# The expert products of a fused two-layer kernel kept in PSUM on VectorE, and its quantised tail written as int32

**Profiler page.** One profiled execution on the slowest core, in us unless ns is written; L12 is line 12 of the kernel. 1 busy time (PEld: TensorE's weight loads), 2 busy tenths in 40 slices (PEclk: granted clock), 3 DMA queues, 4 the chain that ended last, 5 costly groups with the idle time before them and its releaser, 6 DMA issues.

```text
span 384.9 us, 5568 instructions
## 1 busy us (share of the span) xinstructions
PE 308.3 (80%) x1516; PEld 219.2 (57%) x1516; DVE 305.4 (79%) x712; ACT 211.0 (55%) x395; POOL 137.9 (36%) x99
## 2 busy tenths in 40 slices
PE   4879699996899950896999999999999994692016
PEld 4546455653899720644777777777777772440016
DVE  4768857656799599696999999999999985559982
ACT  3221477783480367825665665665666553359930
POOL 5000458000120002002677777667777766000030
PEclk9966559998565885588999999999999999888558
DMA  5700000005000011001986677766777600000001
GB/s 140 200 1 2 0 0 2 3 3 187 32 1 2 0 35 48 0 2 51 230 184 169 164 167 162 155 150 163 170 162 163 146 2 0 0 0 0 1 0 56
DMA packets 34084, 28.42 MB, mean 74 GB/s; under 512 B 20419, under 2 KB 29647, under 8 KB 33936
## 3 DMA queue, kind: packets, MB, share of 16 engines
q1 hardware_dynamic: 34064, 28.19, 30.4%
HBM read 27.39 MB, written 0.79 MB: 73 GB/s over the span
## 4 chain that ended last, share of the span: by engine, by line
DVE 36%; PE 27%; issue 13%; POOL 12%; ACT 9%; POOLq 1%; DMA 1%; DVEq 0%; ACTq 0%
POOL SQ L413 12%; DVE SQ L1524 6%; ACT qkT L987 5%; PE PS L543 3%; DVE pmax L1646 3%; PE PS L496 2%; PE PS L515 2%; PE PS L702 2%; PE PS L530 2%; PE PS L816 2%; PE PS L801 2%; DVE qkT L1606 2%; PE PS L475 1%; DVE BIG L1494 1%; PE PS L593 1%
## 5 line engine op out<-in xcount | busy, mean ns | idle before, releaser
L413 POOL TENSOR_TENSOR SQ<-SQ,BIG 128x512 f32<-128x512 f32 x64 | 100.5, 1589 | 73.0 <-DVE SQ L1524 41.7
L702 PE MATMUL PS<-hTs,wsplit 128*128 128x512 f32 x384 | 99.2, 394 | 0.0
L702 PEld LDWEIGHTS PS<-hTs,wsplit 128*128 128x128 f32 x384 | 71.9, 188 | 18.2 <-issue 1.6
L1606 DVE TENSOR_TENSOR qkT<-SQ,qkT 128x512 fp32r<-128x512 f32 x64 | 67.0, 1046 | 15.4 <-ACT qkT L987 15.4
L980 ACT ACTIVATE SQ<-PS 128x512 f32<-128x512 f32 (+1 forms) x66 | 39.5, 598 | 56.9 <-PE PS L702 50.2
L702 PE MATMUL PS<-qkT,wsplit 128*128 128x512 f32 x192 | 58.5, 413 | 5.6 <-DVE qkT L1606 4.3
L702 PEld LDWEIGHTS PS<-qkT,wsplit 128*128 128x128 f32 x192 | 33.4, 188 | 25.4 <-DVE qkT L1606 20.0
L1524 DVE TENSOR_TENSOR SQ<-SQ,PS 128x512 f32<-128x512 f32 (+1 forms) x66 | 44.6, 675 | 0.1
L987 ACT ACTIVATE qkT<-SQ 128x512 fp32r<-128x512 f32 x64 | 40.2, 628 | 5.3 <-POOL SQ L413 3.5
L903 ACT ACTIVATE pexp<-PS 128x1024 f32<-128x1024 f32 x32 | 31.0, 1021 | 12.4 <-PE PS L530 12.3
L1614 DVE TENSOR_TENSOR wsplit<-BIG,wsplit 128x384 fp32r<-128x384 f32 x30 | 31.0, 1033 | 0.0
(11 more groups left out here) (334 smaller groups left out, 523.5 us busy)
## 6 DMA issues: line engine op xcount, KB each, us to landing
BIG<-cw_dram SPq DMA_DIRECT2D x60, 256.0 KB, 3.9
BIG<-in_L_cond_W_dram SPq DMA_DIRECT2D x1, 2048.0 KB, 8.5
BIG<-in_L_ffn_We_gate_dram SPq DMA_DIRECT2D x32, 64.0 KB, 3.3
BIG<-in_L_ffn_We_up_dram SPq DMA_DIRECT2D x32, 64.0 KB, 3.0
BIG<-in_L_ffn_We_down_dram SPq DMA_DIRECT2D x32, 64.0 KB, 2.9
xt<-in_x_dram SPq DMA_DIRECT2D x1, 512.0 KB, 3.9
w_f<-in_L_cond_w_f_dram SPq DMA_DIRECT2D x2, 256.0 KB, 4.2
out_dram<-pexp SPq DMA_DIRECT2D x2, 256.0 KB, 2.4
```

What stands on the lines that cost most here:

```text
L413: G.tensor_tensor(hb[:, par, :], tb[:, par, :], ringc[:, j, par * HALF:(par + 1) * HALF], ALU.mult)\
L702: m = T.matmul(dst, w[:, cw_, 0:n], x[:, cx, :], start=(start and i == 0), stop=(stop and i == 2), skip_group_check=skip)
L1606: V.tensor_tensor(hsplit[:, slot, 1, :], hb[:, par, :], hsplit[:, slot, 0, :].bitcast(F32), ALU.subtract).then_inc(sem("lo_done"), 1)
```

**Timings so far.**

| what | before |
| --- | --- |
| time, median of 3 | 386.92 us |
| the profiled execution: time, span | 386.7 us, 384.9 us |
| TensorE matmul busy | 308.3 us (80%) |
| VectorE busy | 305.4 us (79%) |
| ScalarE busy | 211.0 us (55%) |
| GpSimd busy | 137.9 us (36%) |
| 230 to 260 us (expert loop): TensorE, VectorE, ScalarE, GpSimd busy | 29.67, 27.87, 18.83, 20.86 us of 30; granted clock 1.00 |
| 330 to 385 us (quantised tail): the same | 24.02, 38.91, 30.03, 3.03 us of 55; granted clock 0.75 |

**Task.**

```python
# layer 0: hyperbolic attention block, then a mixture of 64 experts, two of whose steps are
def _L0_ffn_ref(...):                       # x: 1024 tokens x 128
    tidx, tw = _gate(x, gate_w, gate_bias)  # 8 of 64 experts for each token
    ...                                     # every expert: silu(x @ We_gate) * (x @ We_up), 64 wide,
                                            # times its mixing weight, @ We_down, summed
# layer 1: an adapter, then
def act_qdq(x):
    qmax = 2.0 ** (ACT_BITS - 1) - 1.0      # ACT_BITS = 16
    scale = jnp.maximum(jnp.max(jnp.abs(x)) / qmax, 1e-12)
    return jnp.clip(jnp.round(x / scale), -qmax - 1.0, qmax) * scale

def fixed_qdq_u16(x):
    scale = 1.0 / 65536.0
    return jnp.clip(jnp.round(x / scale), 0.0, 65535.0) * scale

x = act_qdq(x)
up = act_qdq(x @ lpbq_dequant(w_up).T)
gate = act_qdq(x @ lpbq_dequant(w_gate).T)  # 128 -> 384
sig = fixed_qdq_u16(jax.nn.sigmoid(gate))
gate = act_qdq(gate * sig)
o = act_qdq(gate * up)
return o @ lpbq_dequant(w_down).T
```

**Modification.** In the loop, the product and the mixed value of a unit are written to PSUM banks 6 and 7, in place, and both are made on VectorE; the first two units, while those banks still hold the transposed mixing weights, stay in SBUF. GpSimd makes the low halves of all weights. The order on VectorE becomes product(r), low part(r-1), mixed(r), and ScalarE's high half comes one unit after the Silu where it came two. In the tail, the gate values are read from PSUM for their maximum, and gate, the sigmoid on its grid of 1/65536, and two of three blocks of up are written as int32 by one pass with a scale, without the pair of rounding passes; the factor 1/65536 is taken into a scale.

```diff
@@ -178,6 +178,11 @@
         wsplit = sb("wsplit", [P, WS, 3, 2, P], F32R)
         hmoe = u
         hT = uT
+
+        def mixed_home(par, first):
+
+            return hb[:, par, :] if first else PS[:, 6 + par, :]
+
         cwT = gates[0:NE, :, :, :].rearrange("p b g n -> p (b g n)")
...
@@ -204,6 +209,7 @@
         g2F = qkv[:, :, :, :].rearrange("p a t d -> p a (t d)")
         x1T = xc[:, :, :].rearrange("p t d -> p (t d)")
 
+        gateI, upI, g2I, sgI = (v.bitcast(I32) for v in (gateF, upF, g2F, sgF))
         repeated = [v.rearrange("p t (e k) -> p t e k", e=2) for v in (xc[:, :, :], x1[:, :, :])]
         midT = ar[:, :, :].rearrange("p t d -> p (t d)")
...
@@ -405,29 +411,17 @@
                 G.tensor_tensor(tmp[:, :, :], src[:, :, :], wv[:, :, :], ALU.mult).then_inc(sem("xy_made"), 1)
 
 
-            def mixed(r, par, j, wait_slot=True):
-
-                pool.wait_ge(sem("t_done"), r + 3)
-                if wait_slot:
-                    pool.wait_ge(sem("lo_done"), r - 1)
-                G.tensor_tensor(hb[:, par, :], tb[:, par, :], ringc[:, j, par * HALF:(par + 1) * HALF], ALU.mult)\
-                    .then_inc(sem("h_done"), 1)
-
-            def expert_pair(it, j, peeled=False):
-
-                if not (peeled and j < SPREAD):
-                    pool.wait_ge(sem(f"mix_loaded{j}"), 32 * (it if j < SPREAD else it + 1))
-                for par in range(2):
-                    if peeled and j < SPREAD:
-                        pool.wait_ge(sem("cwT_ready"), 4 + 2 * j + par)
-                    mixed(2 * (RING * it + j) + par, par, j, wait_slot=not (peeled and j == 0))
-
-            pool.wait_ge(sem("down_mm"), 2)
+            def split_low(p, j):
+
+                pool.wait_ge(sem("w_high"), p + 1)
+                G.tensor_tensor(wsplit[:, j, :, 1, :], ringw[:, j, :, :], wsplit[:, j, :, 0, :].bitcast(F32),
+                                ALU.subtract).then_inc(sem("w_split"), 1)
+
             for j in range(RING):
-                expert_pair(0, j, peeled=True)
+                split_low(j, j)
             with pool.Fori(1, PAIRS // RING) as it:
                 for j in range(RING):
-                    expert_pair(it, j)
+                    split_low(RING * it + j, j)
 
             pool.wait_ge(sem("eff_copied"), 2)
             pool.wait_ge(sem("bup_ready"), 2)
@@ -435,8 +429,7 @@
                 G.tensor_tensor(eff[:, :, :], eff[:, :, :], base[:, :].unsqueeze(1).to_broadcast([P, B, D]), ALU.add)\
                     .then_inc(sem("eff_ready"), 1)
 
-            pool.wait_ge(sem("uq_ready"), 3)
-            pool.wait_ge(sem("rounded"), 14)
+            pool.wait_ge(sem("rounded"), 10)
             G.tensor_tensor(sgF[:, 2, :], g2F[:, 2, :], upF[:, 2, :], ALU.mult).then_inc(sem("product_ready"), 1)
 
...
@@ -801,7 +794,7 @@
                 T.matmul(PS[:, n, :], q_wT[:, 3 + n // 2, :], cq[:, n % 2 * HALF:(n % 2 + 1) * HALF],
                          start=True, stop=True).then_inc(sem("g_mm"), 1)
             for n in range(2 * MI):
-                pe.wait_ge(sem("g_copied"), n + 1)
+                pe.wait_ge(sem("g_copied"), n // 2 + 1)
                 T.matmul(PS[:, n, :], q_wT[:, n // 2, :], cq[:, n % 2 * HALF:(n % 2 + 1) * HALF],
                          start=True, stop=True).then_inc(sem("u_mm"), 1)
...
@@ -979,12 +972,12 @@
                 act.wait_ge(sem("gate_mm"), q + 1)
                 A.activation(sil[0:m, par, :], PS[0:m, par, :], ACT.Silu).then_inc(sem("silu_done"), 1)
 
-            def high(r, par, slot, wait_slot=True):
+            def high(r, par, slot, wait_slot=True, first=False):
 
                 act.wait_ge(sem("h_done"), r + 1)
                 if wait_slot:
                     act.wait_ge(sem("down_mm"), r - 1)
-                A.activation(hsplit[:, slot, 0, :], hb[:, par, :], ACT.Copy).then_inc(sem("hi_done"), 1)
+                A.activation(hsplit[:, slot, 0, :], mixed_home(par, first), ACT.Copy).then_inc(sem("hi_done"), 1)
 
             silu(0, 0, 64)
...
@@ -1027,11 +1020,11 @@
                             mixing_copy(n, 3 + n, ringc[:, 0, :], P)
                         for n in range(2):
                             mixing_copy(n, 5 + n, ringc[:, 1, :], P)
-                            high(n, n, n, wait_slot=False)
+                            high(n, n, n, wait_slot=False, first=True)
                     else:
                         silu_routed(STEP * it + k, k % 2)
-                    if not (first and k < 4):
-                        high(STEP * it + k - 2, k % 2, (k - 2) % 4, wait_slot=not (first and k < 6))
+                    if not (first and k < 3):
+                        high(STEP * it + k - 1, (k - 1) % 2, (k - 1) % 4, wait_slot=not (first and k < 5))
                     if k % 2 == 1 and not (last and j >= RING - AHEAD):
                         split_high(RING * it + j, (j + AHEAD) % RING, it + 1 + (j + AHEAD) // RING,
                                    wait_slot=not (first and j < 2))
@@ -1040,8 +1033,7 @@
             with act.Fori(1, UNITS // STEP - 1) as it:
                 expert_units(it)
             expert_units(UNITS // STEP - 1, last=True)
-            for k in range(2):
-                high(UNITS - 2 + k, k % 2, (UNITS - 2 + k) % 4)
+            high(UNITS - 1, 1, 3)
 
 
...
@@ -1061,50 +1053,45 @@
 
             act.wait_ge(sem("qsc_ready"), 1)
             rounded(cq[:, HALF:TOK], cF[:, HALF:TOK], 0).then_inc(sem("rounded"), 1)
-            for n in range(2 * MI):
-                act.wait_ge(sem("g_mm"), n + 1)
-                A.activation(gateF[:, n // 2, n % 2 * HALF:(n % 2 + 1) * HALF], PS[:, n, :], ACT.Copy)\
-                    .then_inc(sem("g_copied"), 1)
+            for m in range(MI - 1):
+                act.wait_ge(sem("g_max"), m + 1)
+                A.activation(gateF[:, m, :], up_banks(m), ACT.Copy).then_inc(sem("g_copied"), 1)
 
             A.activation(table_scratch[:, :], magic[:, :], ACT.Sigmoid)
 
+            def whole(dst, src, i):
+
+                return A.activation(dst, src, ACT.Copy, scale=qsc[:, i, 1:2])
+
             act.wait_ge(sem("qsc_ready"), 2)
-            for m in range(1, MI):
-                rounded(gateF[:, m, :], gateF[:, m, :], 1).then_inc(sem("rounded"), 1)
-            for m in range(1, MI):
-                act.wait_ge(sem("rounded"), 1 + m)
-                A.activation(gateF[:, m, :], gateF[:, m, :], ACT.Identity, bias=magic_neg[:, 0:1])\
-                    .then_inc(sem("rounded"), 1)
-                if m == 1:
-                    act.wait_ge(sem("gq_ready"), 2)
-                    A.activation(sgF[:, 0, :], gateF[:, 0, :], ACT.Sigmoid, scale=qsc[:, 1, 2:3])\
-                        .then_inc(sem("sig_ready"), 1)
-            act.wait_ge(sem("rounded"), 4)
-            A.activation(sgF[:, 1, :], gateF[:, 1, :], ACT.Sigmoid, scale=qsc[:, 1, 2:3]).then_inc(sem("sig_ready"), 1)
-            act.wait_ge(sem("rounded"), 5)
-            A.activation(sgF[:, 2, :], gateF[:, 2, :], ACT.Sigmoid, scale=qsc[:, 1, 2:3]).then_inc(sem("rounded"), 1)
-
+            act.wait_ge(sem("g_copied"), MI - 1)
+            whole(gateI[:, 2, :], up_banks(2), 1).then_inc(sem("g_copied"), 1)
+            for m in range(2):
+                whole(gateI[:, m, :], gateF[:, m, :], 1).then_inc(sem("rounded"), 1)
+                if m == 0:
+                    act.wait_ge(sem("gq_ready"), 1)
+                act.wait_ge(sem("rounded"), 2 + 2 * m)
+                A.activation(sgF[:, m, :], gateI[:, m, :], ACT.Sigmoid, scale=qsc[:, 1, 2:3]).then_inc(sem("rounded"), 1)
+                act.wait_ge(sem("rounded"), 3 + 2 * m)
+                A.activation(sgI[:, m, :], sgF[:, m, :], ACT.Copy, scale=65536.0).then_inc(sem("sig_ready"), 1)
+            act.wait_ge(sem("g_copied"), MI)
+            A.activation(sgF[:, 2, :], gateI[:, 2, :], ACT.Sigmoid, scale=qsc[:, 1, 2:3]).then_inc(sem("rounded"), 1)
             act.wait_ge(sem("rounded"), 6)
-            A.activation(sgF[:, 2, :], sgF[:, 2, :], ACT.Identity, bias=grid[:, 0:1]).then_inc(sem("rounded"), 1)
-            act.wait_ge(sem("rounded"), 7)
-            A.activation(sgF[:, 2, :], sgF[:, 2, :], ACT.Identity, bias=grid_neg[:, 0:1])\
-                .then_inc(sem("rounded"), 1)
-
-            def up_integers(m, count):
-                rounded(upF[:, m, :], up_banks(m), 2).then_inc(sem("rounded"), 1)
+            A.activation(sgI[:, 2, :], sgF[:, 2, :], ACT.Copy, scale=65536.0).then_inc(sem("sig_ready"), 1)
+
+            act.wait_ge(sem("qsc_ready"), 3)
+            def two_steps(dst, src, i, count):
+
+                rounded(dst, src, i).then_inc(sem("rounded"), 1)
                 act.wait_ge(sem("rounded"), count)
-                A.activation(upF[:, m, :], upF[:, m, :], ACT.Identity, bias=magic_neg[:, 0:1])\
-                    .then_inc(sem("uq_ready"), 1)
-
-            act.wait_ge(sem("qsc_ready"), 3)
-            up_integers(0, 9)
-            up_integers(1, 10)
-            up_integers(2, 11)
```

(131 more changed lines are left out.)

**Predicted.** The prediction took VectorE as the loop's bound before and TensorE after. Savings of 8.3 + 1.5 + 0.7 + 2.3 = 12.8 us, a fifth off for new waits, were said to leave 11: forecast 376.0 us, range 371 to 382.

**After the run.** The kernel now needs 2.9% less time.

The changed kernel takes 374.76 us (median of 4 runs, 373.20 to 375.54) against 386.05 us before (median of 4 runs, one more than the 386.92 rests on): a ratio of 0.9711, 95% interval 0.9679 to 0.9743, so 11.3 us faster. The profiled execution took 375.5 us, with a span of 373.7.

The account below looks back on a forecast made before the run.

Parts of the forecast that it names:

- VectorE sets the pace: Expert loop before: VectorE carries 0.675 + 1.046 + 1.033/2 = 2.24 us per unit, against 2.245 us measured for a unit.
- Three passes on VectorE at 0.675 us or less: Changed loop: each pass of a unit has one operand in PSUM, so VectorE needs 2.03 us or less.
- TensorE takes over at 2.09 to 2.12 us a unit: Changed loop: nine matmuls at a pitch of 0.232 us make 2.09 us, up to 2.12 with small waits.
- The loop's 8.3 us and 2.2 at its ends: Expert loop: 64 units x 0.13 = 8.3 us saved; ends: 1.5 us at the last unit, about 0.7 at filling.
- The weights on GpSimd: Changed loop: low halves of weights leave VectorE (0.52 us per unit); GpSimd has about 1.2 us per pair.
- The tail's 2.3 us: Quantised tail: two rounding passes over gate and two sigmoid-grid passes go; 2.3 us saved.
- The fear for the later product: Quantised tail: part of the later product is lost to GpSimd, since it has two SBUF operands; counted within 2.3 us.
- a fifth off for new waits: Whole kernel: the summed saving of 12.8 us is cut by a fifth for new waits, said to leave 11.

**Why the prediction was right in its time and wrong in its cause.**

The forecast was 376.0 us, range 371 to 382; measured were 374.76. Most of the gain came where it was put, in the expert loop, whose new pace is the TensorE bound that was named. The reason given for the old pace of the loop was wrong. The saving was reckoned as the measured old pace less that bound, so the wrong reason did not enter the time. The loop makes 32 pairs of experts, each in two units of 512 tokens.

**The main cause.** A low part is VectorE's subtraction over the hidden values of a unit, a weight pass its subtraction over the weights of a pair. In the kernel before, one in two of VectorE's low parts of the hidden values met a GpSimd multiplication at work. It read two SBUF tiles, as GpSimd did, and did not run until GpSimd had ended. Rows of the trace of before show it:

```profile
250.92 3.18 POOL L413 TENSOR_TENSOR SQ<-SQ,BIG 128x512 f32<-128x512 f32 x2 [1.31 <-DVE SQ L1524]
...
253.22 1.43 DVE L1606 TENSOR_TENSOR qkT<-SQ,qkT 128x512 fp32r<-128x512 f32 x1 [0.28 <-ACT qkT L987]
...
254.57 0.68 DVE L1524 TENSOR_TENSOR SQ<-SQ,PS 128x512 f32<-128x512 f32 x1
...
255.41 1.60 POOL L413 TENSOR_TENSOR SQ<-SQ,BIG 128x512 f32<-128x512 f32 x1 [1.31 <-DVE SQ L1524]
```

GpSimd ends at 254.10 and the low part at 254.65. That closes a ring, in which GpSimd's next pair waits behind what it held up itself: two GpSimd passes 3.18, the low part behind them 0.55, the next product at the pitch of 0.60, 0.16 to hand over to GpSimd, together 4.49 us, which is the pair's measured time. Without the hold the low part would take 0.69 us instead of 1.43, and the ring 4.49 - 0.74 = 3.75 us by estimate, less than the 4.17 that TensorE needs. The changed low part reads PSUM and is never held. The old kernel with only that operand moved to PSUM (its values then being others; work, order and waits stayed) took 374.56 us against 385.71; nothing else of the change was in it. The Trainium skill, "SBUF — State Buffer", section "Who interferes with whom", has this as a rule: a VectorE instruction with two SBUF inputs contends with a GpSimd instruction that reads SBUF, and one with at most one, outside the 2-port modes, does not; the ports that the two share are an exclusive lock, and issue order decides who blocks. The traces agree: 1.43 us, and 1.78 in the old kernel with its weight passes cut short, for a two-input pass that GpSimd was ahead of, 0.69 us for the one with a PSUM input.

**The step that failed: "VectorE sets the pace".** The prediction added VectorE's mean durations to 2.24 us a unit, found the unit's 2.245 us, and took the match for a cause. But two terms of that sum, 1.046 us of low part and 1.033 us of weight pass, contained waiting: with GpSimd idle, those passes take 0.69 and 0.55 us. The old kernel with VectorE's weight passes cut to 8 of 128 columns took 386.03 us against 386.16, with VectorE 3.5 us less busy in every 30. Taking work off VectorE was worth nothing there. The prediction saw that the pass of 1.046 had two SBUF operands and the one of 0.675 had not; it used that to price the new passes, and did not ask what it said of the old ring.

**Three passes on VectorE at 0.675 us or less: right within 3%.** They take 0.693, 0.687 and 0.690 us and follow each other at 0.60. That they had one operand in PSUM was essential: with product and mixed value in SBUF and all else as changed, the kernel took 398.47 us, and with GpSimd idle as well 379.01.

**TensorE takes over at 2.09 to 2.12 us a unit: right,** at 4.17 / 2 = 2.085. It is the reason why two quite different kernels, the changed one and the old one with a single operand moved, end within half a microsecond of each other: both loops run into the same bound.

**The loop's 8.3 us and 2.2 at its ends: the 8.3 was short in the trace.** From the scaling of the mixing weights to the sum after the loop 12.2 us went; (4.49 - 4.17) x 32 = 10.2 of them is the pace, which leaves 2.0 for the ends. The 8.3 was too small because the new pace was taken as 2.245 - 0.13 = 2.115 us a unit and came out at 2.085. The same trace lost 1.6 us ahead of that stretch, and by whole times the changed loop with the tail of before gave 10.0 us (376.15 against 386.16), so what the loop is worth is known to about 2 us.

**The weights on GpSimd: right that it fits,** at 1.03 us a pass instead of 1.2. With that work back on VectorE the kernel took 377.51 us, so this part is worth 2.8 us. It comes once the ring is gone: in the kernel before, cutting most of that work from VectorE was worth nothing.

**The tail's 2.3 us: partly.** From the first to the fourth maximum 27.68 us became 25.63, so 2.05. The fear for the later product came true. Timeline of the changed tail, with 1024 elements a pass:

```profile
351.60 1.23 DVE L1706 TENSOR_TENSOR SQ<-qkv,BIG 128x1024 f32<-128x1024 int32 x1
...
353.31 2.34 POOL L433 TENSOR_TENSOR SQ<-qkv,BIG 128x1024 f32<-128x1024 f32 x1 [47.16 <-ACT qkv L1087]
354.37 2.37 DVE L1706 TENSOR_TENSOR SQ<-qkv,BIG 128x1024 f32<-128x1024 int32 x1 [0.29 <-ACT qkv L1064]
```

The second product starts behind GpSimd, which ends at 355.65, and ends at 356.74, 1.09 later; the first, with GpSimd idle, took 1.23. Fourth to fifth maximum went from 9.77 to 10.15 us. That the hold made the difference is not shown: the old tail behind the new loop also took 359.73 - 349.59 = 10.14, with no VectorE product held there, but with 0.49 us between the end of GpSimd's product and the maximum that waits for it, where the kernel before has 0.11. A loss that the prediction did not have came at the end: the last 48 matmuls took 7.25 us before and 8.27 after. Whether it belongs to the change is told in the last section. Net, the tail gave about 1.3 us by whole times (376.15 against 374.76) and 0.7 by the traces of before and after.

**The sum.** The terms made 12.8 us, and "a fifth off for new waits" was said to leave 11; a fifth is 2.6 and leaves 10.2, so 11 is a seventh off. 11.3 were measured. By the traces the loop gave more than its term and the tail less, and 1.6 us were lost ahead of the loop. The deduction, wrongly worked and meant for other waits, covered the difference. The forecast also started from 386.92 us, the median of three runs before; with the fourth it is 386.05. That the total fits so well is in part luck.

**What to carry to other kernels.**

A mean duration above what the same shape takes elsewhere in the same kernel can be waiting and not work: before adding durations to a load, compare the pass with its twin (1.046 against 0.675 us here) and look at what the other engine did when it ended. Where VectorE and GpSimd share a loop, count the SBUF inputs of each VectorE pass; moving one to PSUM can be worth more than moving work between engines: one operand brought 11.2 us here. GpSimd itself cannot have that home: the Trainium skill, "PSUM — Partial Sum Buffer", section "The four PSUM rules", says that it cannot touch PSUM, which no run here shows.

**What the runs showed that was not expected.**

- The held pass ended 0.55 and 0.56 us behind GpSimd for 512 elements and 1.09 for 1024, in four kernels and both parts of the program. That is its own length (0.69 and 1.23 us) less 0.14: nearly its whole work comes after the hold, so that what the hold costs depends on how far GpSimd has got.
- GpSimd waits as well. Its pass of 512 elements took 1.61 us (median) in the kernel before and 1.31 with the low part reading PSUM, so that the ring's two passes of 3.18 us hold about 0.6 us of waiting for VectorE by estimate. In the tail of before, its product of 1024 elements started behind one of VectorE's and took 3.03 us, where it took 2.34 in the changed tail with VectorE behind it:

```profile
366.71 1.23 DVE L1730 SCALAR_TENSOR_TENSOR SQ<-qkv,BIG 128x1024 f32<-128x1024 f32 x1
367.10 3.03 POOL L440 TENSOR_TENSOR SQ<-qkv,BIG 128x1024 f32<-128x1024 f32 x1 [42.14 <-ACT qkv L1107]
```

- A small amount of GpSimd work is enough: 1.11 us in a pair of 4.82 made the version with product and mixed value in SBUF 19.5 us slower than with GpSimd idle.
- The last 48 matmuls took 7.25, 7.35, 7.34 and 7.53 us in the traces of four kernels with the old tail, and 8.27, 8.46 and 8.37 in three with the new one; in a fourth only 35 of the 48 are on record. In all eight the granted clock stands at 0.50, which is 1.2 GHz, when they begin, after TensorE has mostly waited for maxima. Windows of before, then of after, with TensorE, weight load, VectorE, ScalarE and GpSimd busy and the granted clock in the column behind them:

```profile
374.00:376.00 2.00, 1.99 (x9) 1.99 (x10) 1.97 (x4) 1.38 (x2) 0.00 (x0) 0.50 0.00 0
376.00:378.00 2.00, 2.00 (x14) 2.00 (x14) 0.17 (x2) 0.00 (x0) 0.00 (x0) 0.64 0.00 0
378.00:381.30 3.30, 3.25 (x30) 3.06 (x28) 0.76 (x2) 0.00 (x0) 0.00 (x0) 1.00 0.02 5
```

```profile
361.80:363.80 2.00, 2.00 (x9) 2.00 (x10) 1.97 (x4) 1.37 (x2) 0.00 (x0) 0.50 0.00 0
363.80:365.80 2.00, 2.00 (x11) 2.00 (x10) 0.16 (x2) 0.00 (x0) 0.00 (x0) 0.50 0.00 0
365.80:367.80 2.00, 2.00 (x13) 2.00 (x13) 0.00 (x0) 0.00 (x0) 0.00 (x0) 0.61 0.03 8
```

  With the new tail the lower level lasts about 2 us longer in these two traces, which costs 1 us. By such windows it lasts over 1 us longer in each of the four traces with the new tail than in any of the four with the old one, so it is likely that this belongs to the new tail; that is not shown, and why the clock rises later there stays open.
